# Last expert of each 16-head layer with experts: VectorE subtracts and scales the third and fourth quarter, GpSimd the first two

## The diff under test

In the last expert of each of the two layers (3 and 7), GpSimd adds the rounding constant to the third and fourth quarter first and signals each, then does its own two quarters to the end. VectorE subtracts the constant from the third and fourth quarter and scales them back. It does so between its last piece of the attention (L833) and the residual add (L837).

```diff
--- before.py
+++ after.py
@@ -104,7 +104,7 @@
                                "keys_high0 keys_high1 keys_low0 keys_low1 values_high0 values_high1 values_low const_id const_zero const_ones const_copied "
                                "var_ready std_ready xn_ready xnT_psum xnT_ready dve_chain act_chain pool_chain "
                                "w_loaded0 w_loaded1 out_stored ln_chain "
-                               "raw_loaded w_exp w_scaled w_bits w_coded w_turned codes_loaded scale_rows")
+                               "raw_loaded w_exp w_scaled w_bits w_added w_coded w_turned codes_loaded scale_rows")
     free = [i for i in range(256) if nc.free_contains(i)]
     k.turns = [range(max(free) + 1 - SEMS[0], max(free) + 1),
                range(max(free) + 1 - SEMS[0] - SEMS[1], max(free) + 1 - SEMS[0])]
@@ -832,6 +832,8 @@
                 dve.wait_ge(s.oT_low, XH)
                 nc.vector.scalar_tensor_tensor(oT[:, 0:P], O[1][:, 0, 0, :], 1.0 / XPUP, oT[:, 0:P], ALU.mult, ALU.add)\
                     .then_inc(s.oT_ready, 1)
+                if experts is not None:
+                    expert_end(k, dve, weigh, experts + 3)
                 dve.wait_ge(s.out_done, XH + 1)
                 k.dve_n += 1
                 nc.vector.tensor_tensor(k.x[:].rearrange("p b d -> p (b d)"), OUT,
@@ -3066,21 +3068,39 @@
 PIECES = 4
 
 
+def in_pieces(ap):
+    piece = WE // PIECES
+    return [ap[:, j * piece:(j + 1) * piece] for j in range(PIECES)]
+
+
+def in_blocks(ap):
+    return ap.rearrange("p (n k) -> p n k", k=BLK)
+
+
+def expert_end(k, dve, w, e):
+
+    nc, g = k.nc, k.g
+    y, r, coded = (in_pieces(ap) for ap in (raw_expert(k, e), w.round[:], coded_expert(k, e)))
+    blocks = WE // PIECES // BLK
+    chain = Chain(dve, g.dve_chain, k.dve_n)
+    for j in range(PIECES // 2, PIECES):
+        dve.wait_ge(g.w_added, PIECES // 2 * (e // 4) + j - PIECES // 2 + 1)
+        last = nc.vector.tensor_tensor(y[j], y[j], r[j], ALU.subtract)
+    chain(last)
+    for j in range(PIECES // 2, PIECES):
+        ex = w.exp[:, e % 4, j * blocks:(j + 1) * blocks]
+        nc.vector.tensor_tensor(in_blocks(coded[j]), in_blocks(y[j]), each_block(ex), ALU.mult).then_inc(g.w_coded, 1)
+    k.dve_n = chain.n
+
+
 def experts_pool(k, pool, w, first):
 
     nc, g = k.nc, k.g
     chain = Chain(pool, g.pool_chain, k.pool_n)
-    piece = WE // PIECES
-    blocks = piece // BLK
-
-    def parts(ap):
-        return [ap[:, j * piece:(j + 1) * piece] for j in range(PIECES)]
-
-    def in_blocks(ap):
-        return ap.rearrange("p (n k) -> p n k", k=BLK)
+    blocks = WE // PIECES // BLK
 
     for e in range(first, first + FE // 2):
-        y, r, coded = parts(raw_expert(k, e)), parts(w.round[:]), parts(coded_expert(k, e))
+        y, r, coded = in_pieces(raw_expert(k, e)), in_pieces(w.round[:]), in_pieces(coded_expert(k, e))
         ex = [w.exp[:, e % 4, j * blocks:(j + 1) * blocks] for j in range(PIECES)]
         inv = [w.inv[:, e % 4, j * blocks:(j + 1) * blocks] for j in range(PIECES)]
         pool.wait_ge(g.w_exp, 2 * e + 2)
@@ -3094,13 +3114,18 @@
             nc.gpsimd.tensor_scalar(y[j], y[j], E4M3_TOP, -E4M3_TOP, ALU.min, ALU.max)
             last = nc.gpsimd.tensor_scalar(r[j], r[j], E4M3_LOW, ROUND, ALU.max, ALU.mult)
         chain(last)
-        for j in range(PIECES):
+        shared = e % 4 == 3
+        if shared:
+            for j in range(PIECES // 2, PIECES):
+                nc.gpsimd.tensor_tensor(y[j], y[j], r[j], ALU.add).then_inc(g.w_added, 1)
+        own = range(PIECES // 2 if shared else PIECES)
+        for j in own:
             last = nc.gpsimd.tensor_tensor(y[j], y[j], r[j], ALU.add)
         chain(last)
-        for j in range(PIECES):
+        for j in own:
             last = nc.gpsimd.tensor_tensor(y[j], y[j], r[j], ALU.subtract)
         chain(last)
-        for j in range(PIECES):
+        for j in own:
             nc.gpsimd.tensor_tensor(in_blocks(coded[j]), in_blocks(y[j]), each_block(ex[j]), ALU.mult)\
                 .then_inc(g.w_coded, 1)
     k.pool_n = chain.n
```

## The computation

```python
def mxfp8_qdq(x):                      # blocks of 32 along the last axis
    xb = x.reshape(shp[:-1] + (shp[-1] // BLOCK, BLOCK))
    amax = jnp.max(jnp.abs(xb), axis=-1, keepdims=True)
    exp = jnp.floor(jnp.log2(jnp.where(amax > 0, amax, 1.0)))
    scale = jnp.exp2(jnp.clip(exp - E4M3_MAX_POW2, -127.0, 127.0))
    q = jnp.clip(xb / scale, -E4M3_MAX, E4M3_MAX).astype(jnp.float8_e4m3fn)
    return (q.astype(x.dtype) * scale).reshape(shp)
...
w13q = mxfp8_qdq(w13)
...
w2q = mxfp8_qdq(w2)
...
x = x + _L2_xattn_ref(_layernorm(x, axis=-1), ctx_1024, mask_BxS2_bf1, L2_xattn_Wq, ...)
x = x + _L2_attn_ref(_layernorm(x, axis=-1), ...)
x = x + _L2_ffn_ref(_layernorm(x, axis=-1), ...)
x = x + _L3_xattn_ref(_layernorm(x, axis=-1), ctx_1024, mask_BxS2_bf1, L3_xattn_Wq, ...)
x = x + _L3_attn_ref(_layernorm(x, axis=-1), ...)
x = x + _L3_ffn_ref(_layernorm(x, axis=-1), ...)
```

## The kernel as it stood

| | |
|---|---|
| median of 3 executions | 1396.73 us (1393.96 to 1396.95) |
| the profiled execution | 1397.63 us |
| its span in the trace | 1395.8 us |
| busy: TensorE, VectorE, ScalarE, GpSimd | 1244.0, 1083.4, 921.8, 328.4 us |
| mean granted TensorE clock | 0.953 of full speed |
| L2_xattn: GpSimd's last group, start + duration | 923.00 + 3.20 us |
| L2_xattn: VectorE's residual add, and next layer's first work | 923.25 + 0.69 us, 926.54 us |
| L3_xattn: GpSimd's last group, start + duration | 1299.90 + 3.20 us |
| L3_xattn: VectorE's residual add, and next layer's first work | 1300.15 + 0.69 us, 1303.45 us |

### Its profile

The page is one execution under the profiler, slowest core; times in us unless marked ns, Lnnn a source line. Parts: engine busy times, 40 slices in busy tenths (PEclk is TensorE's granted clock), DMA queues, the critical chain, the costliest instruction groups (busy, mean ns, idle before and its releaser), DMA issues. The chain is left out here.

```text
span 1395.8 us, 23097 instructions
## 1 busy us (share of the span) xinstructions
PE 1244.0 (89%) x8563; PEld 827.1 (59%) x8563; DVE 1083.4 (78%) x2073; ACT 921.8 (66%) x1293; POOL 328.4 (24%) x336
## 2 busy tenths in 40 slices
PE   6999999578879988878989999978798899999897
PEld 3666766454335545556756666655585566666654
DVE  6777885686878989939488988955896899989454
ACT  5777776745656877733267777735794777778464
POOL 3000000101341101000016265350362164464300
PEclk8999999789988999998999999989999999999999
DMA  7999997011009999993169999940662899989500
GB/s 277 171 192 180 185 180 142 30 63 36 1 12 152 194 183 185 184 197 112 48 123 208 188 193 175 176 126 0 214 203 86 150 182 178 187 168 176 114 1 8
DMA packets 548595, 194.66 MB, mean 139 GB/s; under 512 B 534920, under 2 KB 535304, under 8 KB 546952
## 3 DMA queue, kind: packets, MB, share of 16 engines
q1 hardware_dynamic: 548496, 193.37, 68.7%
HBM read 58.85 MB, written 0.26 MB: 42 GB/s over the span
## 5 line engine op out<-in xcount | busy, mean ns | idle before, releaser
L462 PE MATMUL ps<-ctxT,L_xattn_qk 128*128 128x512 f16 x1152 | 269.1, 384 | 0.8 <-DVE L_xattn_mx L742 0.5
L766 DVE SCALAR_TENSOR_TENSOR arena<-L_xattn_sm,L_xattn_rr,arena 128x1024 f16<-128x1024 f32 x192 | 260.5, 1397 | 9.4 <-ACT arena L612 9.4
L597 ACT ACTIVATE L_xattn_sm<-L_xattn_sm,L_xattn_mx 128x2048 f32<-128x2048 f32 x96 | 192.3, 2003 | 73.9 <-DVE L_xattn_mx L742 72.5
L612 ACT ACTIVATE arena<-L_xattn_sm,L_xattn_rr 128x1024 f16<-128x1024 f32 x192 | 210.0, 1141 | 5.2
L462 PEld LDWEIGHTS ps<-ctxT,L_xattn_qk 128*128 128x128 f16 x1152 | 112.3, 99 | 129.2 <-issue 8.4
L484 PE MATMUL ps<-arena,ctx 128*128 128x256 f16 x1488 | 177.6, 273 | 0.0
L484 PEld LDWEIGHTS ps<-arena,ctx 128*128 128x128 f16 x1488 | 145.6, 98 | 31.7
L742 DVE CUSTOM_DVE_ANT_0 L_xattn_sm<-ps,L_xattn_bias 128x1024 f32<-128x1024 f32 x96 | 117.0, 1219 | 55.0 <-issue 54.9
L742 DVE CUSTOM_DVE_ANT_0 L_xattn_sm<-ps,L_xattn_bias,L_xattn_mx 128x1024 f32<-128x1024 f32 x96 | 123.2, 1283 | 1.9 <-DVE L_xattn_mx L742 1.6
L475 PE MATMUL ps<-arena,ctx 128*128 128x128 f16 x1488 | 100.8, 222 | 10.6 <-DMA arena<-arena 10.5
L475 PEld LDWEIGHTS ps<-arena,ctx 128*128 128x128 f16 x1488 | 92.3, 99 | 26.0 <-DMA arena<-arena 14.1
(11 more groups left out here) (557 smaller groups left out, 2134.6 us busy)
## 6 DMA issues: line engine op xcount, KB each, us to landing
L_ffn_ring<-in_L_ffn_experts SPq DMA_DIRECT2D x34, 384.0 KB, 3.6
arena<-in_L_xattn_w SPq DMA_DIRECT2D x36, 320.0 KB, 3.7
arena<-in_L_ffn_experts SPq DMA_DIRECT2D x8, 768.0 KB, 8.6
arena<-in_L_xattn_w SPq DMA_DIRECT2D x6, 640.0 KB, 7.8
arena<-arena SPq DMA_TRANSPOSE x193, 4.5
arena<-in_L_ffn_codes SPq DMA_DIRECT2D x1, 3072.0 KB, 14.1
arena<-in_L_attn_w SPq DMA_DIRECT2D x1, 2163.0 KB, 19.2
arena<-in_L_attn_w SPq DMA_DIRECT2D x2, 1026.0 KB, 5.0
```

The costliest lines, as they stand in the source:

```text
L462: last = nc.tensor.matmul(ps[:, at, :], qk[:, h // 2, qp, h % 2, b * P:(b + 1) * P], k.ctxT[:, cp, b, at * 512:(at + 1) * 512], start=(a = ...
L597: nc.scalar.activation(sm[:, u % 2, :], sm[:, u % 2, :], ACT.Exp, bias=mx[:, u % 2, 1:2], scale=-1.0, accum_out=rs[:, u % 2:u % 2 + 1]).th ...
L612: nc.scalar.mul(pp[:, u % 2, 0, at], sm[:, u % 2, at], rr[:, u % 2:u % 2 + 1]).then_inc(s.p_high, 1)
L766: nc.vector.scalar_tensor_tensor(pp[:, u % 2, 1, at], sm[:, u % 2, at], rr[:, u % 2:u % 2 + 1], pp[:, u % 2, 0, at], ALU.mult, ALU.subtrac ...
```

## Forecast, written ahead of the run

The prediction took GpSimd's late finish to bound the ends of the two 16-head layers with experts: 2 x 2.06 = 4.1 us saved, 1396.7 - 4.1 = 1392.6 us, with a range of 1390.0 to 1396.0 us.

## Measured

The kernel needs nearly the same time, 0.45% less.

The changed kernel took 1390.24 us (median of 6 executions, 1385.80 to 1393.68), against 1396.84 us before (6 executions). The ratio is 0.9955, with a 95% interval of 0.9938 to 0.9972: 6.3 us faster (3.9 to 8.7; the two medians alone differ by 6.6 us). The profiled execution is the slowest of the six, 1393.68 us, with a span of 1391.9 us.

What follows compares the result with a forecast made beforehand.

Steps and rivals of the forecast that it cites:

- GpSimd sets the end of the two layers: End of both 16-head layers with experts: GpSimd finishes last, so up to 2.06 us per layer hang on it.
- Everything behind starts earlier by that much: After the two boundaries: all later work, loads and transposes included, moves earlier by the 4.1 us saved.
- VectorE has room for the share: Before the residual add: VectorE is idle for 5.13 us, enough for four operations on 384 elements.
- the cautious figure: VectorE's four operations at the rate seen beside GpSimd: 4.6 us, ending at 922.9 us, which still fits.
- The first estimate: VectorE's four operations at 0.69 us per 512 elements: about 2.2 us, ending near 920.5 us.
- GpSimd was to end 1.2 us ahead of the residual add's end: Layer end: 3.5 us less work lets GpSimd end near 922.7 us; the 1.2 us slack should cover its stretching.
- The way to no gain: VectorE and GpSimd slow each other, or VectorE delays the residual add: 1397.5 us; chance of within 0.2% was 0.26.

## Looking back

### Why the prediction was right, and where it was short

The forecast was 1392.6 us, 4.1 us less than before; measured were 1390.24 us, 6.3 us less (3.9 to 8.7). The side was right, and the measured median lies just inside the lower end of the range, 1390.0 us. The mechanism at the boundary was right; the sum took nothing for TensorE's clock.

- **GpSimd sets the end of the two layers: right.** Before, the next layer began 2.60 us after the residual add, held by GpSimd's last multiplications. With half of that tail moved, it begins 0.54 us after the add. That is 2.06 us per layer and 4.1 us in all, as forecast. When three fills made GpSimd late again, with VectorE's share unchanged, the kernel took 1397.86 us against 1398.20 before: no gain was left.
- **"Everything behind starts earlier by that much", and no more: this step missed.** It took TensorE's speed as untouched by the boundary. While GpSimd finished, TensorE stood idle for 3.33 us, and the next layer began at a granted clock of 0.50 (1.2 GHz); the other one at 0.59. In the profiled execution of the changed kernel TensorE was idle for 1.26 us, and both clocks were 1.00. That the clock alone is worth microseconds is shown by the kernel before with 12 matmuls behind TensorE's last real one: its boundary still took 2.61 us, its mean granted clock over all executions was 0.961 instead of 0.953, and it was 6.0 us faster (3.8 to 8.4). The same 12 matmuls took 4.8 us off the kernel with the fills (1393.03 against 1397.86).
- **How much of the change's gain is clock is not settled.** 6.3 us (3.9 to 8.7) less the 4.1 us of the boundaries leaves 2.2, and the interval holds zero; a second measurement on another chip gave 9.4 us (6.1 to 12.4) by its ratio and 6.8 by its medians. The changed kernel's mean granted clock over its six executions, 0.958, lies between the 0.953 before and the 0.961 with the 12 matmuls. The two traces do not price it either. The two untouched layers behind the boundaries took 50.61 and 33.40 us instead of 52.76 and 35.00, 3.75 us together, but only 0.57 of the first 2.15 lie at the layer's start; most of the rest is another fall of the clock more than 40 us later. And the last layer took 1.62 us more than before, as much as the layer ahead of it had won. With 1.26 us of idle time the clock still fell at two of the six such boundaries behind the layers with experts, once in a second trace of the changed kernel itself. The Trainium skill, "TensorE: Matmul & The Clock Gate", section "What's actually happening", calls the gate run-variable, since its phase against the kernel isn't fixed; the two unequal traces of one kernel agree.
- **VectorE has room for the share: right, but only by the cautious figure.** The first estimate, 2.2 us for four operations of 384 elements (0.69 x 384 / 512 x 4 is 2.1), was mis-sized. The subtractions took 1.36 us each and the multiplications 1.21, 4.98 us in all, close to the 4.6 us worked out from an operation seen slow beside GpSimd (which end at 918.12 + 4.6 = 922.7, not 922.9). The 0.69 us came from the residual add, which reads one input from PSUM and ran at that speed beside GpSimd's multiplications; the share's operations read both inputs from SBUF. They ended 0.19 us ahead of the residual add, which still began 0.73 us after TensorE's last matmul began, against 0.74 before. The run that left GpSimd's four subtractions out and gave VectorE nothing bears this out within its noise: ratio 0.9958 (0.9942 to 0.9974) against 0.9955.
- **GpSimd was to end 1.2 us ahead of the residual add's end, and ended 0.19 us ahead.** Its two subtractions took 1.24 us each beside VectorE, not 0.96, and its two multiplications 1.07, not 0.80. It had a little more room than that: from GpSimd's end to the next layer took 0.34 us before, and from the add's end 0.54, so GpSimd left the path by 0.39 us.
- **The way to no gain** (both engines slowing each other until nothing is won) was a real danger, and missed by 0.19 us on VectorE and 0.39 us on GpSimd.

The main cause of the gain: GpSimd no longer ends last, which takes 2.06 us from each of two layer boundaries and shortens TensorE's idle time there from 3.33 to 1.26 us, so that the next layer can begin at the full clock: at three of four such boundaries traced in the changed kernel, against none of two before. A slow start costs 0.4 to 1.0 us in the one of those layers and 1.6 in the other (33.40 to 35.00). How the gain splits between the two parts on average is bounded only loosely by these runs.

### What to carry to other kernels

Where layers end in a meeting of all engines, look at which engine arrives last, and price its lateness twice: the wait itself, and the slow clock of TensorE that can follow a long idle time. A few matmuls whose results nobody reads, placed behind TensorE's last real one, won about as much here (6.0 us) as shortening the wait did, and held nothing back, as they end ahead of the last engine; on top of the shorter wait no further gain of theirs could be measured. Do not read the price of one slow start off the length of a layer in two traces: compare the first instructions behind it, and look for other falls of the clock in the layer. When elementwise work with both inputs in SBUF is split between VectorE and GpSimd at the same time, count it at the slowed rate of both, here 2.3 times the undisturbed time for VectorE's multiplication (1.24 us against 0.54) and 1.3 times for GpSimd's subtraction (1.24 against 0.96).

### What the runs showed of the hardware

- An idle time of 1.26 us can be followed by the slow clock or not, in the same kernel: 1.00 in one trace, 0.57 in the next, at the same boundary.
- VectorE's subtraction with two inputs in SBUF took 1.36 us for 384 elements beside GpSimd's, though one with two inputs in SBUF on 512 elements takes 0.69 us when GpSimd is quiet (at 934.85 us of the kernel before); GpSimd's went from 0.96 to 1.24 us at the same time. In the run with the fills, VectorE's two multiplications took 1.71 us together instead of 2.34: 1.24 us for the first, and 0.54 for the second, which ran beside a fill, which reads nothing. The Trainium skill, "SBUF — State Buffer", section "Who interferes with whom", says that a VectorE instruction with two SBUF inputs contends with a GpSimd instruction that reads SBUF and not with one that only writes; both rows agree.
